# Causal attention in a four-layer kernel: first-pass scores in two double banks, second-pass scores in three single banks

**Profile.** How to read it: one execution, slowest core, us unless ns; L and a number is a source line. 1 busy time by engine, 2 the same in 40 slices (tenths; PEclk the granted TensorE clock), 3 DMA queues, 4 the chain that set the end, 5 groups by cost and what they waited for, 6 DMA issues and landing times. The chain is left out here.

```text
span 1830.6 us, 25450 instructions
## 1 busy us (share of the span) xinstructions
PE 1370.0 (75%) x7309; PEld 743.2 (41%) x7309; DVE 1236.3 (68%) x2350; ACT 891.7 (49%) x1652; POOL 928.8 (51%) x752
## 2 busy tenths in 40 slices
PE   6848888878889758679455489999999998712655
PEld 2323333333333547579353234443343343212553
DVE  7999999999986322123177698889879887251224
ACT  5846565656657224246134136655555556601323
POOL 1579998989870460510625202122454454754664
PEclk8969999899999678779587789999999999955767
DMA  1047000000000325456243322121121113301216
GB/s 51 0 163 249 1 1 1 0 0 0 0 0 1 106 62 158 124 152 186 81 111 92 110 56 56 31 54 28 45 77 37 36 40 98 55 7 50 78 52 234
DMA packets 124876, 122.68 MB, mean 67 GB/s; under 512 B 30162, under 2 KB 103103, under 8 KB 122360
## 3 DMA queue, kind: packets, MB, share of 16 engines
q1 hardware_dynamic: 102860, 97.47, 19.2%
q0 software_dynamic: 10240, 15.79, 3.0%
q10 hardware_dynamic: 11660, 8.01, 1.5%
HBM read 76.68 MB, written 50.52 MB: 69 GB/s over the span
## 5 line engine op out<-in xcount | busy, mean ns | idle before, releaser
L1986 DVE TENSOR_REDUCE t_negm<-t_ps 128x1 f32<-128x512 f32 (+4 forms) x624 | 369.0, 640 | 59.0 <-PE t_ps L2253 34.1
L1961 ACT ACTIVATE t_PT<-t_ps_s 128x1024 f32<-128x1024 f32 (+3 forms) x384 | 294.3, 811 | 234.6 <-PE t_ps_s L2272 225.9
L464 POOL TENSOR_TENSOR s_HC<-s_H,X 128x1024 f32<-128x1024 f32 x128 | 307.2, 2420 | 41.3 <-DVE s_H L585 30.7
L629 PE MATMUL ps_y<-s_HC,ident 128*128 128x512 f32 x512 | 264.0, 641 | 20.2 <-POOL s_HC L464 18.6
L2253 PE MATMUL t_ps<-heads 128*128 128x512 bf16 (+3 forms) x768 | 234.0, 341 | 42.5 <-DVE t_negm L1986 21.9
L1895 POOL TENSOR_SCALAR_AFFINE_SELECT t_PT<-t_PT 128x512 f32<-128x512 f32 x128 | 84.7, 662 | 317.1 <-ACT t_PT L1961 316.2
L2272 PE MATMUL t_ps_s<-heads 128*128 128x512 bf16 (+3 forms) x768 | 181.3, 329 | 8.6 <-ACT t_CXT L1933 5.2
L1082 ACT ACTIVATE f_HT<-f_ps_h,f_b 128x128 f32<-128x128 f32 x340 | 96.6, 371 | 179.3 <-remote 116.6
L2287 PE MATMUL t_ps_c<-t_PT,t_VG 128*32 128x512 f32 (+3 forms) x1536 | 164.3, 501 | 1.5 <-POOL t_PT L1895 1.2
L1047 POOL DMA_INDIRECT f_YG<-expert_rows_out,f_idx_s x64 | 64.4, 1007 | 189.2 <-DMA expert_rows_out<-f_YB 170.6
L525 ACT ACTIVATE s_dA<-m_DT,s_A 128x512 f32 (+1 forms) x192 | 127.5, 712 | 61.1 <-DVE s_H L585 60.3
(11 more groups left out here) (332 smaller groups left out, 2436.6 us busy)
## 6 DMA issues: line engine op xcount, KB each, us to landing
f_w<-in_W_dram SPq DMA_DIRECT2D x93, 256.0 KB
heads<-token_expert_rows SPq DMA_DIRECT2D x8, 1024.0 KB, 13.5
token_expert_rows<-X SPq DMA_DIRECT2D x42, 192.0 KB, 2.6
heads<-q_parts SPq DMA_DIRECT2D x42, 192.0 KB
heads<-k_parts SPq DMA_DIRECT2D x14, 576.0 KB
expert_rows<-X SPq DMA_DIRECT2D x27, 192.0 KB, 2.4
f_XS<-expert_rows SPq DMA_DIRECT2D x19, 256.0 KB, 3.1
expert_rows_out<-f_YB ACTq DMA_DIRECT2D x19, 256.0 KB, 3.7
```

Of the source, the lines that this page charges most:

```text
L464: nc.gpsimd.tensor_tensor(HC[:, g % RING], H[:, g % RING], row_wide(C_sb[:, g % RING, :], 2), ALU.mult).then_inc(s_hc, 2)
L629: nc.tensor.matmul(ps_y[c][:], ident[:], HC[:, g % RING, c, :], start=g == 0, stop=g == N - 1, skip_group_check=True).then_inc(s_y, 1)
L1961: nc.scalar.activation(PT[:, n % RP, 2 * p:2 * p + 2, 0:wd], src, ACT.Exp, scale=DK ** -0.5).then_inc(s_exp, 1)
L1986: nc.vector.tensor_reduce(out, ps_1[use % BANKS1][:, 0:h * width].rearrange("p (h k) -> p h k", h=h), AX.X, ALU.max, negate=True).then_inc ...
```

**Timings so far.**

- time, median of 3 runs: 1839.66 us (1836.88 to 3327.21)
- profiled execution: its own time, its span: 1832.36 us, 1830.6 us
- busy, whole span: TensorE, VectorE, ScalarE, GpSimd: 1370.0, 1236.3, 891.7, 928.8 us
- first-pass maxima: first and last start: 1028.6 us, 1543.5 us
- first-pass maxima (L1986): count, busy: 624, 369.0 us
- second-pass exponentials (L1961): count, busy: 384, 294.3 us
- matmuls of first pass, second pass, product (L2253, L2272, L2287): busy: 234.0, 181.3, 164.3 us

**Computes.**

```python
q = jnp.einsum('bsd,hdk->bhsk', embeddings, Wq) + bq[None, :, None, :]
k = jnp.einsum('bsd,hdk->bhsk', embeddings, Wk) + bk[None, :, None, :]
v = jnp.einsum('bsd,hdk->bhsk', embeddings, Wv) + bv[None, :, None, :]
scores = jnp.einsum('bhqk,bhsk->bhqs', q, k) / jnp.sqrt(jnp.float32(dk))
scores = jnp.where(causal_mask, jnp.float32(-1000000000.0), scores)
weights = jax.nn.softmax(scores, axis=-1)
ctx = jnp.einsum('bhqs,bhsk->bhqk', weights, v)
return ctx.transpose(0, 2, 1, 3).reshape(b, s, d) @ Wo + bo
```

**Modification.** The ring of the first pass becomes two regions of two banks (1024 columns), so that a row of up to 1024 keys is one item with one maximum: 22 items for a group instead of 39, and no join. Short rows are taken several heads at a time, up to 1024 columns. The second pass's scores use a ring of three single banks, one head each, instead of two double banks; the exponential is one instruction per head instead of one per pair, and TensorE waits for each bank by itself. The three bank counts are PSUM's eight banks before (3 + 4 + 1) and after (4 + 3 + 1). The turned rows (`turn_rows`, `turned`) take their places in the ring of three.

```diff
-    for c in range(2):
-        for qt in range(c * PER, QT):
-            n = CH // min((qt + 1) * P - c * CH, CH) if qt else 2
-            for j in range(0, GH, n):
-                yield j, n, qt, c
+    for qt in range(QT):
+        n = GH if qt < 2 else 2 if qt < PER else 1
+        for j in range(0, GH, n):
+            yield j, n, qt
 ITEMS = list(pieces())
...
-BANKS1 = 3
+BANKS1 = 2
+RS = 3
...
+def last_item(gi):
+
+    return use_of(gi - 2, "item", NI - 1) if gi >= 2 else gi * (NI + 1) + NI - 1
...
-def pair_use(gi, n):
-
-    return 2 * (gi * NB + n) + 2 * sum(at <= (gi, n) for at in TURNS)
+def score_use(gi, n):
+
+    return GH * (gi * NB + n) + 2 * sum(at <= (gi, n) for at in TURNS)
...
-        ps_1 = [bank(f"ps_1{k}") for k in range(BANKS1)]
-        ps_s = [bank(f"ps_s{p}", 2) for p in range(2)]
+        ps_1 = [bank(f"ps_1{k}", 2) for k in range(BANKS1)]
+        ps_s = [bank(f"ps_s{k}") for k in range(RS)]
...
-        AHEAD = 2
+        AHEAD = RS
...
-                    nc.scalar.activation(CXT[:, p, :], ps_s[p][:, 0:CH], ACT.Copy).then_inc(s_exp, 1)
+                    nc.scalar.activation(CXT[:, p, :], ps_s[(turn_use(q, k) + p) % RS][:], ACT.Copy).then_inc(s_exp, 1)
...
-                    for p in range(2):
-                        act.wait_ge(s_st, pair_use(gi, n) + p + 1)
-                        act.wait_ge(s_pv, gi * NB + n + 1)
-                        src = ps_s[p][:].rearrange("p (j t) -> p j t", j=2)[:, :, 0:wd]
-                        nc.scalar.activation(PT[:, n % RP, 2 * p:2 * p + 2, 0:wd], src, ACT.Exp, scale=DK ** -0.5).then_inc(s_exp, 1)
+                    act.wait_ge(s_pv, gi * NB + n + 1)
+                    for j in range(GH):
+                        use = score_use(gi, n) + j
+                        act.wait_ge(s_st, use + 1)
+                        nc.scalar.activation(PT[:, n % RP, j, 0:wd], ps_s[use % RS][:, 0:wd], ACT.Exp, scale=DK ** -0.5).then_inc(s_exp, 1)
...
-                j, h, qt, c = ITEMS[n]
-                width = min((qt + 1) * P - c * CH, CH)
+                j, h, qt = ITEMS[n]
+                width = (qt + 1) * P
+                step = width if qt < 2 or h == 1 else CH
                 dve.wait_ge(s_p1, use + 1)
-                out = (negm2[:, g % 2, j:j + h, qt - PER] if c else negm[:, g % 2, j:j + h, qt])
-                nc.vector.tensor_reduce(out, ps_1[use % BANKS1][:, 0:h * width].rearrange("p (h k) -> p h k", h=h),
-                                        AX.X, ALU.max, negate=True).then_inc(s_mx, 1)
-                if n == NI - 1:
-                    dve.wait_ge(s_mx, use + 1 + BANKS1)
-                    nc.vector.tensor_tensor(negm[:, g % 2, :, PER:QT], negm[:, g % 2, :, PER:QT], negm2[:, g % 2], ALU.min).then_inc(s_cmb, 1)
+                rows = ps_1[use % BANKS1][:, 0:h * step].rearrange("p (h k) -> p h k", h=h)[:, :, 0:width]
+                nc.vector.tensor_reduce(negm[:, g % 2, j:j + h, qt], rows, AX.X, ALU.max, negate=True).then_inc(s_mx, 1)
...
-                width = min((qt + 1) * P - c * CH, CH)
-                diagonal = qt // PER == c
+                width = (qt + 1) * P
+                step = width if qt < 2 or h == 1 else CH
                 if n == 0:
                     pe.wait_ge(s_ld[g], (b + 1) * LOADS)
                 pe.wait_ge(s_mx, use + 1)
                 for u in range(h):
-                    mm = nc.tensor.matmul(out[:, u * width:(u + 1) * width], Q[g][:, j + u, qt * P:(qt + 1) * P],
-                                          K[g][:, j + u, c * CH:c * CH + width], start=True, stop=not diagonal, skip_group_check=True)
-                    if diagonal:
-                        mm = nc.tensor.matmul(out[:, (u + 1) * width - P:(u + 1) * width], identb[:], mask[:], start=False, stop=True,
-                                              skip_group_check=True)
+                    for lo in range(0, width, CH):
+                        hi = min(lo + CH, width)
+                        nc.tensor.matmul(out[:, u * step + lo:u * step + hi], Q[g][:, j + u, qt * P:(qt + 1) * P], K[g][:, j + u, lo:hi],
+                                         start=True, stop=hi < width, skip_group_check=True)
+                    mm = nc.tensor.matmul(out[:, u * step + width - P:u * step + width], identb[:], mask[:], start=False, stop=True,
+                                          skip_group_check=True)
                 mm.then_inc(s_p1, 1)
...
-                pe.wait_ge(s_cmb, gi + 1)
+                pe.wait_ge(s_mx, last_item(gi) + 1 + BANKS1)
...
-            def scores(gi, n, p):
+            def scores(gi, n, j):
 
                 g = gi % NG
                 c, kt, r = BLOCKS[n]
                 wd = CH - r * P
-                pe.wait_ge(s_exp, pair_use(gi, n) + p - 1 + AHEAD)
-                for h in range(2):
-                    mm = nc.tensor.matmul(ps_s[p][:, h * CH:h * CH + wd], K[g][:, 2 * p + h, kt * P:(kt + 1) * P],
-                                          Q[g][:, 2 * p + h, c * CH + r * P:(c + 1) * CH], start=True, stop=True)
-                mm.then_inc(s_st, 1)
+                use = score_use(gi, n) + j
+                pe.wait_ge(s_exp, use + 1)
+                nc.tensor.matmul(ps_s[use % RS][:, 0:wd], K[g][:, j, kt * P:(kt + 1) * P],
+                                 Q[g][:, j, c * CH + r * P:(c + 1) * CH], start=True, stop=True).then_inc(s_st, 1)
...
-                            scores(gi, n, x)
+                            scores(gi, n, 2 * x)
+                            scores(gi, n, 2 * x + 1)
```

More of the change, by code:

```diff
@@ L1707, in unit @@
     return q + lo // PER
-def pair_use(gi, n):
-    return 2 * (gi * NB + n) + 2 * sum(at <= (gi, n) for at in TURNS)
+def score_use(gi, n):
+    return GH * (gi * NB + n) + 2 * sum(at <= (gi, n) for at in TURNS)
 def turn_use(q, k):
     if q == BATCH - 1:
-        return 2 * TG * NB + 2 * len(TURNS) + 2 * k
-    return pair_use(*TURNS[2 * q + k]) - 2
+        return GH * TG * NB + 2 * len(TURNS) + 2 * k
+    return score_use(*TURNS[2 * q + k]) - 2
 def attend_and_route(nc, io, keep, dram, slots):
@@ L1734, in attend_and_route @@
         negm = sb("negm", [P, 2, GH, QT])
-        negm2 = sb("negm2", [P, 2, GH, PER])
         mrest = sb("mrest", [GH * QT, P])
@@ L1774, in attend_and_route @@
         s_ml = [sem(f"max_loaded{g}") for g in range(NG)]
-        s_p1, s_mx, s_cmb, s_mp = (sem(n) for n in ("bank_filled", "bank_read", "max_joined", "max_parts"))
+        s_p1, s_mx, s_mp = (sem(n) for n in ("bank_filled", "bank_read", "max_parts"))
         s_st, s_exp, s_mk, s_pv, s_vg = (sem(n) for n in ("scores2", "exped", "masked", "context", "v_group"))
@@ L1814, in _ @@
                     maxima(gi + 1)
-                sp.wait_ge(s_st, pair_use(gi, NB - 1) + 2)
+                sp.wait_ge(s_st, score_use(gi, NB - 1) + GH)
                 if b + 1 < BATCH:
@@ L1892, in _ @@
                     if kt >= c * PER:
-                        pool.wait_ge(s_exp, pair_use(gi, n) + 2 + AHEAD)
+                        pool.wait_ge(s_exp, score_use(gi, n) + GH + AHEAD)
                         part = PT[:, n % RP, :, 0:P]
@@ L2011, in divide @@
                     dve.wait_ge(s_st, turn_use(b - 2, 0) + 2)
-                src = ps_1[use % BANKS1][:].rearrange("p (t j n) -> p t j n", t=PER, n=VW)
+                src = ps_1[use % BANKS1][:, 0:CH].rearrange("p (t j n) -> p t j n", t=PER, n=VW)
                 nc.vector.reciprocal(den[:, c], src[:, :, :, DK]).then_inc(s_dr, 1)
@@ L2046, in projected @@
                 rows = X[:, q * QTR + h * PER:q * QTR + (h + 1) * PER, :].rearrange("p t n -> p (t n)")
-                nc.vector.tensor_tensor(rows, rows, ps_1[use % BANKS1][:], ALU.add).then_inc(s_mx, 1)
+                nc.vector.tensor_tensor(rows, rows, ps_1[use % BANKS1][:, 0:CH], ALU.add).then_inc(s_mx, 1)
             def statistics(q):
@@ L2282, in product @@
                 else:
-                    pe.wait_ge(s_exp, pair_use(gi, n) + 2 + AHEAD)
+                    pe.wait_ge(s_exp, score_use(gi, n) + GH + AHEAD)
                 if kt == 0:
@@ L2303, in turn_rows @@
                     pe.wait_ge(s_mx, use_of(NG * (q + 1), "context", 1) + 1 + BANKS1)
-                pe.wait_ge(s_exp, turn_use(q, k) + p - 1 + AHEAD)
+                pe.wait_ge(s_exp, turn_use(q, k) + p + 1)
                 for t in range(PER):
                     row = XM[:, q * QTR + p * PER + t, 0:P] if k else CX[:, q % 2 * QT + p * PER + t, :]
-                    mm = nc.tensor.transpose(ps_s[p][:, t * P:(t + 1) * P], row, ident[:])
+                    mm = nc.tensor.transpose(ps_s[(turn_use(q, k) + p) % RS][:, t * P:(t + 1) * P], row, ident[:])
                 mm.then_inc(s_st, 1)
```

**Outcome.** Change in run time: +4.0%.

The changed kernel takes 1905.5 us in the median (1902.22 to 1913.83), the kernel before 1835.57 us in the same runs: ratio 1.0395, 95% interval 1.0374 to 1.0416, slower by some 70 us. The forecast was 1872 us, within 1842 to 1908: the direction and, by 2.5 us, the range held, the size did not. Against the 1839.66 us it started from, it told of +32 us, less than half of what came.

The account below looks back on a forecast made before the run. TensorE was taken to bound the loop, VectorE only the two first passes ahead of it. Bank waits of 51 us, less 15 in the loop and 4 ahead, gave +32 us: 1872 us, range 1842 to 1908.

Parts of the forecast that it names:

- TensorE sets the pace in the loop, and its matmuls stay the same.: While groups of heads are worked through, TensorE is busy 59.94 of 60 us; its matmuls keep number and size.
- Score 3 waits 0.4 us for its bank in 8 of 12 blocks, 51 us.: Second pass: score 3 waits for head 0's exponential, fills hiding it in only 4 of 12 blocks; 51 us over 16 groups.
- VectorE's 17 fewer instructions save 2.1 us a group, which takes 15 us from TensorE's waits in the loop, and 4 us ahead of it.: First-pass maxima: 39 to 22 a group, about 126 ns fixed each; saves about 15 us in the loop, 4 ahead.
- ScalarE can carry twice the exponentials.: While groups of heads are worked through, ScalarE has 20 of 60 us to spare.
- If TensorE's busy time hid waits for VectorE, the time would fall to about 1805 us.: Rival: 2.1 us saved in all 16 groups, fills cover the exponentials, about 1805 us; faster by over 2% given 0.10.

**Why the direction was right and the size was not.**

The changed kernel took 1905.5 us, the kernel before 1835.57. The main cause is the ring of three score banks. A block has four heads, so score 3 needs the bank of score 0 of the same block, and TensorE, in order and full, stands still until the exponential of score 0 is done. With that half of the change alone (three banks, one exponential per head, the first pass of before) the kernel took 1892.35 us, and with a fourth score bank 1833.74 us: 58.6 us for one bank, of some 70 us that the whole change costs. The rest, 10 to 13 us, comes with the wide first pass.

- *TensorE sets the pace in the loop, and its matmuls stay the same.* Right. It was busy for 59.94 of 60 us before, and 54.5 after at the same granted clock (1.00). From the first to the last second-pass score it took 72.6 us longer, everything around that stayed within 1.1 us.
- *Score 3 waits 0.4 us for its bank in 8 of 12 blocks, 51 us.* The mechanism was right, the term too small. Score 3 started 0.48 us late in most blocks where it waited: the exponential began 0.48 us after score 0 started, 0.10 us after its end, and score 3 some 0.05 us after the exponential's end, where the forecast had 0.07 us for both hand-overs between the engines. And it was late in 150 blocks instead of 128. Eight of the 22 more are blocks of the last two groups, which have no first-pass items to spread, so that nothing covers the wait in them. The other 14 are one block in each group before: it has an item between scores 1 and 2, but ScalarE copies the context there just before the exponentials (0.63 us), and score 3 starts about 0.35 us late all the same. Summed over the starts in the trace it is 72.1 us. That this is nearly the 72.6 us by which the loop grew is in part luck: without the wide first pass 66.8 us of late starts went with 58 to 60 us of time.
- *VectorE's 17 fewer instructions save 2.1 us a group, which takes 15 us from TensorE's waits in the loop, and 4 us ahead of it.* This step failed, in its size and in its worth. The saving was 0.9 us a group: VectorE's busy time in the maxima fell from 369.0 to 353.9 us, 55 ns for each of the 272 instructions saved and not 126, because neighbours overlap (the 624 short maxima add up to 399 us by their mean of 640 ns, but kept VectorE busy for 369.0; the 352 wide ones add up to 361 and took 353.9). Nor was the full saving worth 19 us: with each maximum of the old kernel over 7/8 of its columns, which did take 2.1 us a group from VectorE, the kernel gained 11 us, 4.3 ahead of the loop, as forecast, but 6.7 in the loop. In the changed kernel even that is lost: TensorE waits 19.8 us for maxima at its item matmuls in the loop, where it was 13.4 (the 15.5 us of the forecast's row also held waits ahead of the loop), and ahead of the loop 1.1 us are saved. What was overlooked is that the wider regions take a place from the ring, from three to two. With short items the third place alone is worth 53.6 us (1887.31 against 1833.74 us); with regions of 1024 columns no run isolates it, and the first-pass half as a whole loses 10 to 13 us.
- *ScalarE can carry twice the exponentials.* It can. With 768 of them and four banks the time was level with before (ratio 1.0011).
- *If TensorE's busy time hid waits for VectorE, the time would fall to about 1805 us.* It did not: with 2.1 us a group less work for VectorE the loop of the old kernel shrank by 6.7 us of 513.6 only.

So the forecast of +32 us fell some 38 us short of the 70 measured: 21 us in the size of the wait (72 less 51), and 15 and 4 us of relief of which about 1 came. What is left open is how the 10 to 13 us of the wide first pass divide. Against the kernel with three score banks and the old first pass the trace shows three things grown: score 3's delay by 5 us (72.1 against 66.8), TensorE's waits in the loop for maxima by 5 us (23.1 against 17.7, without the join), and two waits of a product for GpSimd's masks, 5.3 us, which that kernel does not have. No run isolates one of them. Moving score 3 behind the product took back 33 us, moving an item in front of it 17 us; in both the waits for the first pass and for masks grew, so neither order reached the old time.

**What to carry to other kernels.**

When a ring shrinks, go through the order of the engine that sets the pace and ask for each place which instruction of the same round holds its bank; here four producers on three banks made the last one wait for the first one's consumer, in every round with nothing long enough between them. Price that wait from start to start, hand-overs on both sides included, and look separately at the rounds that have nothing to fill it with. Take the size of a saving from busy times with their overlap, not from the listed means. Work saved on an engine off the path is worth only the waits that it ends, and less again if the saving is bought with a place in the ring between the two.

**What the runs showed of the hardware.**

Twice as many exponentials at half the size cost ScalarE little: 768 took 320.3 us in the changed kernel, 384 took 294.3 us before. A 512-wide one is listed with 612 ns, but four in a row took 2.06 us, 0.52 us each, so neighbours overlap by about 0.1 us. The same holds for VectorE: maxima of 512 columns are listed with 682 ns, and 384 of them kept it busy for 244.8 us, 638 ns each. A saving worked out from the listed means of 512 and 384 columns (126 ns an instruction) was therefore too high here: the change saved 55 ns an instruction (369.0 - 353.9 us over 272).
